# Eight products of raw blocks instead of seven in the first group of h1

### Which function is being tuned?

```python
x = layernorm(x + attn(x))            # 8 x 2048 x 1024; linear attention with decay, 16 heads
def ffn(x):
    h = silu(x @ w1.T * s1) * (x @ w2.T * s2)        # 1024 -> 4096: "u"
    h = gelu(h @ h1.T * s1h)                         # 4096 -> 4096: "h1"
    h = gelu(h @ h2.T * s2h)                         # 4096 -> 4096: "h2"
    return h @ w3.T * s3                             # 4096 -> 1024: "w3"
x = layernorm(x + ffn(x))
```

### What was edited?

Group 0 joins the plain groups in both token blocks: eight products of the raw blocks (A11, A21, A12, A22 with the four quarters of u), through a fourth PSUM bank. The evacuation of u writes its four quarters straight to B11, T6, T7 and B22, where T6 and T7 first hold the raw off-diagonal quarters. The five small sums behind each pair of u tiles and the sums of group 0's weight blocks go. The bulk sums T1, T4, T3, T7 and T6 are made beside group 0 and the start of group 1.

```diff
-PLAIN = (16, 32)
+PLAIN = (0, 16, 32)
...
 # TensorE, products
-                    if g in (17, 33) and k >= 2:
-                        t.wait_ge(v_t, 10 * tb + (5 if g == 33 else 0) + k - 1)
+                    if g - 1 in PLAIN and k >= 2:
+                        t.wait_ge(v_t, 15 * tb + 5 * (g // 16) + k - 1)
...
-                        if g == 0 and k == 0 and c in (0, 15):
-                            t.wait_ge(v_tu, 16 * tb + 15 + c // 15)
 # TensorE, plain
-                    if k == 0:
+                    if k == 0 and g == 0:
+                        t.wait_ge(*evac(AT[("u", tb, 30, 1, 1)]))
+                    elif k == 0:
                         t.wait_ge(s_g, 4 * (hh - 1))
-                    elif k in (4, 6):
+                    elif k in (4, 6) and g > 0:
                         t.wait_ge(d_rl[k // 2 - 2], 16 * (2 * tb + g // 16))
                     for c in range(16):
-                        if k == 0 and c == 15:
+                        if k == 0 and c == 15 and g == 0:
+                            t.wait_ge(*evac(AT[("u", tb, 31, 1, 1)]))
+                        elif k == 0 and c == 15:
                             t.wait_ge(s_g, 4 * hh)
...
 # VectorE, evacuation of u
-                    dst = ((opnd("h1", tb, B11, i), TB12), (TB21, opnd("h1", tb, B22, i)))[ot // 16][th]
-                    if 16 * tb + i > 0:
-                        v.wait_ge(v_tu, 16 * tb + i)
-                    if tb == 1 and i == 0:
-                        v.wait_ge(v_q, 14)
+                    dst = opnd("h1", tb, ((B11, T6), (T7, B22))[ot // 16][th], i)
                     v.scalar_tensor_tensor(dst, bank, cf("s2", ot, 1), tmpa(PAIRNO[d]), ALU.mult, ALU.mult
                                            ).then_inc(done, 1)
-                    if ot >= 16 and th == 1:
-                        b11, b22 = opnd("h1", tb, B11, i), opnd("h1", tb, B22, i)
-                        for src in ((i, 0), (i, 1), (i + 16, 0), (i + 16, 1)):
-                            v.wait_ge(*evac(AT[("u", tb, src[0], src[1], 1)]))
-                        v.tensor_tensor(opnd("h1", tb, T1, i), b11, b22, ALU.add)
-                        v.tensor_tensor(opnd("h1", tb, T4, i), b11, TB21, ALU.subtract)
-                        v.tensor_tensor(opnd("h1", tb, T3, i), b22, TB12, ALU.subtract)
-                        v.tensor_tensor(opnd("h1", tb, T7, i), TB21, b22, ALU.add)
-                        v.tensor_tensor(opnd("h1", tb, T6, i), b11, TB12, ALU.add).then_inc(v_tu, 1)
...
 # VectorE, bulk sums: T1 waits for the last u tile in group 0, T4 and T3 for no reload there
-                v.wait_ge(s_g, 4 * gh(tb, g))
+                if g == 0:
+                    v.wait_ge(*evac(AT[("u", tb, 31, 1, 1)]))
+                else:
+                    v.wait_ge(s_g, 4 * gh(tb, g))
...
-            def first_sums(tb, tl):
-                if tl == ("u", tb, 30, 1, 1):
-                    sum_s5(tb, 0)
-                elif tl == ("u", tb, 15, 1, 1):
-                    sum_s2(tb, 0)
-                elif tl == ("u", tb, 31, 1, 1):
-                    sum_s1(tb, 0)
-                    differences(tb, 0)
...
 # ScalarE: two waits of group 0 move to group 1, one to the first GELUs
-                if g == 0:
+                if g == 1:
                     s.wait_ge(*evac(AT[("u", tb, 31, 0, 1)]))
                     s.wait_ge(*evac(AT[("u", tb, 31, 1, 1)]))
```

More of the change, by code:

```diff
@@ L65 @@
 ROWS_AT = {0: 0, 1: 2}
-PLAIN = (16, 32)
+PLAIN = (0, 16, 32)
 NEXT = {"h1": "h2", "h2": "w3"}
 def prod(tb, g, k=0):
-    return tb * (NG * 7 + 2) + g * 7 + sum(x < g for x in PLAIN) + k
+    return tb * (NG * 7 + len(PLAIN)) + g * 7 + sum(x < g for x in PLAIN) + k
 def seven(tb, g):
-    return tb * (NG - 2) + g - sum(x < g for x in PLAIN)
+    return tb * (NG - len(PLAIN)) + g - sum(x < g for x in PLAIN)
 PAIR_A = {0: ((2, 7), (3, 8), (1, 9)), 1: ((8, 7), (9, 2), (1, 3))}
@@ L215, in build @@
         p_pr = sem("p_pr")
-        v_s, v_c, v_tu, v_t, v_r, v_ac, v_q = (
-            sem("v_s"), sem("v_c"), sem("v_tu"), sem("v_t"), sem("v_r"), sem("v_ac"), sem("v_q"))
+        v_s, v_c, v_t, v_r, v_ac, v_q = (
+            sem("v_s"), sem("v_c"), sem("v_t"), sem("v_r"), sem("v_ac"), sem("v_q"))
         s_c, s_g, s_q = sem("s_c"), sem("s_g"), sem("s_q")
@@ L346, in build @@
         SQ = TP[:].bitcast(F32)
-        TB12, TB21 = TP[:, 0:512], TP[:, 512:1024]
         EB, CB, MC = TMPA[:, 0:512], TMPA[:, 512:1024], MB[:]
@@ L849, in diff_t4 @@
                 p = PLACE[GROUPS[g][0], tb]
-                v.wait_ge(d_rl[0], 16 * (2 * tb + g // 16))
+                if g > 0:
+                    v.wait_ge(d_rl[0], 16 * (2 * tb + g // 16))
                 v.tensor_tensor(place(p[T4], 0, 8), place(p[B11], 0, 8), place(p[T7], 0, 8), ALU.subtract)
@@ L856, in diff_t3 @@
                 p = PLACE[GROUPS[g][0], tb]
-                v.wait_ge(d_rl[1], 16 * (2 * tb + g // 16))
+                if g > 0:
+                    v.wait_ge(d_rl[1], 16 * (2 * tb + g // 16))
                 v.tensor_tensor(place(p[T3], 0, 8), place(p[B22], 0, 8), place(p[T6], 0, 8), ALU.subtract)
@@ L864, in sum_t7 @@
                 v.wait_ge(p_pr, prod(tb, g, 6))
-                v.wait_ge(v_t, 10 * tb + 5 * (g // 16 - 1) + 2)
+                v.wait_ge(v_t, 15 * tb + 5 * (g // 16) + 2)
                 v.tensor_tensor(place(p[T7], 0, 8), place(p[T7], 0, 8), place(p[B22], 0, 8), ALU.add)
@@ L871, in sum_t6 @@
                 v.wait_ge(p_pr, prod(tb, g, 8))
-                v.wait_ge(v_t, 10 * tb + 5 * (g // 16 - 1) + 3)
+                v.wait_ge(v_t, 15 * tb + 5 * (g // 16) + 3)
                 v.tensor_tensor(place(p[T6], 0, 8), place(p[B11], 0, 8), place(p[T6], 0, 8), ALU.add)
@@ L1109, in _ @@
                     todo[2] += 1
-                first_sums(0, tl)
             for g in range(NG):
@@ L1122, in _ @@
                     rows += 1
-                first_sums(1, tl)
             for g in range(NG):
@@ L1197, in gelus @@
                 if g == 0:
-                    s.wait_ge(v_tu, 16 * (tb + 1))
+                    if tb == 1:
+                        s.wait_ge(v_q, 14)
                 if m < 15 and g >= 2:
```

### What does the profiler show before the change?

The page is one execution under the profiler, slowest core; times in us unless marked ns, Lnnn a source line. Parts: engine busy times, 40 slices in busy tenths (PEclk is TensorE's granted clock), DMA queues, the critical chain, the costliest instruction groups (busy, mean ns, idle before and its releaser), DMA issues.

```text
span 2583.4 us, 32914 instructions; the slowest of 8 cores (2572.3 to 2583.4 us)
## 1 busy us (share of the span) xinstructions
PE 2510.5 (97%) x12432; PEld 1138.0 (44%) x12432; DVE 1171.7 (45%) x1491; ACT 505.2 (20%) x769; POOL 208.6 (8%) x389
## 2 busy tenths in 40 slices
PE   7999999999999999999999999999999999999995
PEld 2444444444444444444444444444444444444442
DVE  2564564343433435333337653433333453433377
ACT  3333323211111111111111211111111111111111
POOL 2000000100000000000000001000000000000000
PEclk9999999999999999999999999999999999999997
DMA  9543663735566585565585566345445645455662
GB/s 155 88 72 60 107 131 66 124 67 96 93 107 96 93 158 90 98 106 92 96 159 94 125 128 106 63 89 106 94 94 106 148 97 106 87 101 106 133 124 74
DMA packets 102809, 267.28 MB, mean 103 GB/s; under 512 B 8576, under 2 KB 32256, under 8 KB 102144
## 3 DMA queue, kind: packets, MB, share of 16 engines
q0 software_dynamic: 63504, 205.55, 48.4%
q1 hardware_dynamic: 39152, 59.64, 7.4%
HBM read 442.36 MB, written 28.31 MB: 182 GB/s over the span
## 4 chain that ended last, share of the span: by engine, by line
PE 88%; DMA 7%; DVE 3%; issue 1%; ACT 1%; POOL 0%; DVEq 0%; ACTq 0%; POOLq 0%; SPq 0%
PE PS L675 61%; PE PS L555 17%; PE PS L536 2%; PE PS L519 2%; DMA R<-outT 2%; PE PS L527 2%; PE PS L699 2%; DMA R<-spd 1%; DMA PB<-w3p 1%; PE PS L633 1%; DMA R<-wT 1%; DMA R<-x1d 1%; PE PS L545 1%; DVE R L885 0%; PE PS L599 0%
## 5 line engine op out<-in xcount | busy, mean ns | idle before, releaser
L675 PE MATMUL PS<-R,PB 128*128 128x512 bf16 x5488 | 1194.1, 379 | 3.8 <-DVE R L803 1.5
L675 PEld LDWEIGHTS PS<-R,PB 128*128 128x128 bf16 x5488 | 536.6, 98 | 652.3 <-issue 6.2
L949 DVE TENSOR_TENSOR TMPA<-TMPA,PS 128x512 f32<-128x512 f32 x68 | 46.8, 688 | 396.7 <-PE PS L675 396.7
L555 PE MATMUL PS<-X1T,PB 128*128 128x512 bf16 x1024 | 223.5, 379 | 1.6 <-DVE R L803 1.5
L555 PE MATMUL PS<-PB 128*128 128x512 bf16 x1024 | 221.3, 379 | 0.0
L675 PE MATMUL PS<-X1T,PB 128*128 128x512 bf16 x976 | 216.4, 379 | 0.5 <-DVE TMPA L956 0.5
L675 PE MATMUL PS<-R 128*128 128x512 bf16 x944 | 209.3, 379 | 0.0
L1209 ACT ACTIVATE R<-TMPA,CFS 128x512 bf16<-128x512 f32 x118 | 85.2, 722 | 374.8 <-DVE TMPA L949 221.1
L942 DVE TENSOR_TENSOR TMPA<-PS,TMPA 128x512 f32<-128x512 f32 x68 | 47.0, 691 | 240.7 <-PE PS L675 240.7
L555 PEld LDWEIGHTS PS<-PB 128*128 128x128 bf16 x1024 | 100.2, 98 | 121.2 <-issue 0.6
L555 PEld LDWEIGHTS PS<-X1T,PB 128*128 128x128 bf16 x1024 | 99.3, 98 | 120.8 <-issue 2.2
(11 more groups left out here) (170 smaller groups left out, 2021.5 us busy)
## 6 DMA issues: line engine op xcount, KB each, us to landing
PB<-h2p POOLq DMA_DIRECT2D x96, 512.0 KB, 10.9
PB<-h1p POOLq DMA_DIRECT2D x92, 512.0 KB, 10.8
PB<-w POOLq DMA_DIRECT2D x64, 512.0 KB, 6.2
R<-h1p POOLq DMA_DIRECT2D x36, 512.0 KB, 10.2
R<-h2p POOLq DMA_DIRECT2D x32, 512.0 KB, 9.7
spd<-R SPq DMA_DIRECT2D x58, 256.0 KB, 2.0
PB<-w3p POOLq DMA_DIRECT2D x24, 512.0 KB, 12.1
R<-spd SPq DMA_DIRECT2D x6, 1920.0 KB, 27.0
```

Of the source, the lines that this page charges most:

```text
L555: mm = t.matmul(bank, unit(4 + k % 4, wi * 1024 + c * 128, 128), x1(tb, th, c), start=(c == 0), stop=(c == 7))
L675: mm = t.matmul(bank, unit(u, c * 128, 128), opnd(kind, tb, o, c), start=(c == 0 and k < 3), stop=(c == 15), skip_group_check=True)
```

### What were the times without the change?

| | |
|---|---|
| time, median of 3 runs | 2794.02 us (2582.64 to 2896.86) |
| the profiled execution's time | 2585.05 us |
| its span, slowest core | 2583.4 us (cores 2572.3 to 2583.4) |
| TensorE (PE) busy | 2510.5 us, 97% |
| VectorE (DVE) busy | 1171.7 us, 45% |
| ScalarE (ACT) busy | 505.2 us, 20% |
| granted TensorE clock, mean | 0.990 to 0.992 of full speed |

### What did the forecast say?

TensorE was taken as the limit where the change acts: +6.9 us for two added products, -1.5 us for a removed wait, +5.4 us on 2583.4 us, predicting 2589 us, range 2581 to 2598.

### Faster or slower?

About level: a run takes 0.23% more time than it did.

Over 15 runs of each kernel, taken in turn, the median of all 15 is 2588.98 us with the change and 2582.64 us without it. The ratio is 1.0023, 95% interval 1.0014 to 1.0033: slower by about 5.9 us (0.0023 x 2582.64), with 3.6 to 8.5 us as the interval. The 2794.02 us shown as the time before was the median of three executions, of which two (2794.02 and 2896.86 us) were in a slower state that some executions of either kernel fall into, and the ratio leaves such executions out.

What follows compares the result with a forecast made beforehand.

Steps and rivals of the forecast that it cites:

- the sum: Whole kernel: +6.9 us for added products less 1.5 us for a wait that goes, +5.4 us on a span of 2583.4 us.
- Two products, 3.45 us each, all of it on the path: TensorE, group 0 of h1: seven products become eight in each of two token blocks, adding 2 x 3.45 = 6.9 us.
- The bulk sums are hidden: VectorE beside group 0 and start of group 1: five sums, 4.6 us each, 23 us, cause TensorE no new wait.
- Most of what is removed was hidden, but one wait of 1.5 us goes: Attention's last window: small sums, about 0.42 us each, are mostly hidden; without them TensorE's 1.47 us wait goes, -1.5 us.
- The wait of 1.46 us at the start of h1 in block 1 stays: TensorE, second token block: the plain group also needs bank 1, freed by the last u tile's evacuation, so 1.46 us stays.
- The strong way to the other side: Both token blocks: bulk sums fall whole onto TensorE's path, 2 x 23 us beside 6.9, about 2636 us; chance 0.02.

### Where the prediction was right, and which of its steps failed

The main cause of the outcome: the change adds one product of 16 matmuls to each of two token blocks on an engine that has no idle time there. From the first matmul of h1 to that of h2 it took 386.77 us before, in both blocks, and 390.23 and 390.22 us after, 6.91 us more together. With that one product left out again, and all else of the change kept, the stretch was 386.77 us and the time 0.9995 of the kernel before (0.9985 to 1.0006). With one product added to the kernel before and nothing else, the stretch was 390.23 and 390.22 us and the time 1.0019 (1.0009 to 1.0029). By the Trainium skill (TensorE: Matmul & The Clock Gate, Step-by-step: what each phase is for) matmuls of 512 columns follow each other at 215.7 ns on the full clock; the trace agrees, with 27.63 us for 128, 215.9 ns each.

Two steps of the sum failed. It took the whole wait of 1.5 us in the attention's last window as the gain, where 1.25 us came back. And it put the wait at the start of h1 in the second block at no change, where it grew by 0.36 us. Point by point:

- **"Two products, 3.45 us each, all of it on the path": right.** Measured +3.46 and +3.45 us.
- **"The bulk sums are hidden": right.** These are VectorE's five sums of whole operand blocks, 4.6 us each. Four of them fall beside group 0, where VectorE's work rises from 14.45 to 21.89 us in 28, while TensorE is busy in all 28.00 us of that stretch and of the next. The first three and the two weight sums among them were done 21.5 us after the last u tile, where 21 had been counted. The last two ended at 585.16 and 597.04 us, ahead of the products of group 1 that read them (from about 602 and 605 us). Even with one product less to hide under, group 1 did not wait.
- **"Most of what is removed was hidden, but one wait of 1.5 us goes": right in kind, its size was off.** VectorE lost 29.6 us of work over the kernel, and the end got 1.25 us of it. The wait in the attention's last window fell from 1.47 to 0.22 us and did not vanish. Putting the small sums back brought it to 1.47 us and the stretch from 251.64 to 252.89 us. The sums delayed a chain (masks, row statistics on VectorE, then a table load and two functions on ScalarE, then an evacuation). Without them VectorE's part is 1.87 us shorter, but the table load starts only 1.24 us sooner. These are the chains of waits around it (start, us, what), first before, then after:

```profile
324.64 0.76 DVE R L803
...
332.29 0.70 DVE VR L792
333.03 0.03 issue
333.06 1.28 ACT L1171
```

```profile
328.31 0.02 ACTq L1133
...
328.43 0.05 ACT TMPA L1141
328.48 0.66 issue
329.14 1.28 ACT L1153
```

  Before, the load follows the statistics of VectorE (L792) at once. After, those end at 328.43, and what the load follows is ScalarE's own Silu of a u tile, which began at 328.43 and lasts 0.69 us. I had taken the whole wait as the gain, without asking which engine comes next in it. That the Silu is what keeps the rest of the 1.87 us is read from these chains; no run moved it.
- **"The wait of 1.46 us at the start of h1 in block 1 stays": wrong by a third of a microsecond.** It grew to 1.81 us and the stretch by 0.36 us. It is still the wait for bank 1, but seven waits stand behind that one in TensorE's instructions instead of three, and each costs about 0.1 us once the engine is released. With bank 1 waited for last, and nothing else changed, the idle time was 1.07 us on all cores. On one core of the changed kernel the longer wait (1.98 us there) was followed by a granted clock of 0.50 for eight matmuls, 1.7 us more, which no core of the kernel before had at that place.
- **The sum.** I had +6.9 - 1.5 = +5.4 us; the stretches give +6.91 - 1.25 + 0.36 = +6.02 us and the runs +5.9 us (3.6 to 8.5). The direction and the size of the change come from the added products, as predicted. That the time of 2589 us was met to the decimal (2588.98) is luck: the sum was 0.6 us short, and it was laid on a span of 2583.4 us where the median time before was 2582.64. The first failed step took a wait's length for what removing its cause gives back; the second took an unchanged bank for an unchanged wait.
- **The strong way to the other side**, bulk sums standing whole in TensorE's path (about 2636 us), did not occur: no wait for them is in the trace.

What stays open: the part before the first tile of u was shorter in the profile after (296.8 to 305.4 us on the cores, against 304.9 to 309.1 us), and w3 scatters by 5 us. The first does not need the change: with nothing but one product added to the kernel before, it took 299.7 to 307.2 us. No run isolated either part; the total agrees with the sum without them.

### What carries over to other kernels?

Where one engine is busy in 28.00 of 28 us, as TensorE is here, work added to it costs its full length (3.46 us a product) and work removed from another engine gives back only what stood in a chain that this engine waited for: here 1.25 us for 29.6 us of VectorE's work. Before counting a wait as a gain, look for the next thing that the chain would wait for, on each engine in it. And put the wait that will be satisfied last at the end of a row of waits: here that alone took the idle time from 1.81 to 1.07 us.

### What did the runs show of the hardware?

Waits that are already satisfied are not free when they stand behind one that holds the engine. On TensorE the gap from the end of the releasing evacuation to the first matmul was 0.14 us with none behind it, 0.45 us with three and 0.88 us with seven, so about 0.1 us each ((0.88 - 0.14) / 7). In three cores of the changed kernel the whole wait was 1.98 us instead of 1.81; the cause is open.

A wait of TensorE can be followed by a lower clock. On one core of the changed kernel, behind the wait of 1.98 us, the granted clock was 0.50 from 1657 to 1660 us and eight matmuls followed each other at 0.43 us instead of 0.22; the stretch from h1 to h2 was 1.7 us longer for it. The eight cores' traces of the six kernels have 12 waits of 1.96 to 2.24 us on TensorE between 330 and 2500 us, and such a drop stands behind four of them. None stands behind a shorter wait there, the 24 of 1.46 or 1.07 us at this place among them (the kernel before, the one with a product added, the one with bank 1 waited for last). These are counts of single executions: whether the longer wait brought the drops on was not tested.

Stretches between fixed first matmuls can repeat to 0.01 us over cores and kernels: from h2 to w3 in block 1 it took 390.23 us on all eight cores of all six kernels. In block 0 it took 390.23 us on most cores and up to 1.3 us more on the others. The total time, by contrast, needed 15 runs to tell 6 us with an interval of 5 us.
